# Channel transposes of an image filter moved from TensorE to VectorE, and its w_in copies gathered on ScalarE

### What is the reference?

```python
def _L1_conv_ref(x, w_in, dw_k, fft_filter, w_out):
    P = 8
    x = jnp.einsum('oc,bchw->bohw', w_in, x)            # 32 -> 170 channels
    C2 = x.shape[1]
    xp = x.reshape(b, C2, H // P, P, W // P, P).transpose(0, 1, 2, 4, 3, 5)
    xf = jnp.fft.rfft2(xp.astype(jnp.float32)) * fft_filter
    xp = jnp.fft.irfft2(xf, s=(P, P))                   # a filter on each 8 x 8 patch
    x = xp.transpose(0, 1, 2, 4, 3, 5).reshape(b, C2, H, W)
    y = jax.lax.conv_general_dilated(x, dw_k, window_strides=(1, 1), padding='SAME',
                                     dimension_numbers=('NCHW', 'OIHW', 'NCHW'), feature_group_count=C2)
    hid = C2 // 2                                       # 85
    x1, x2 = (y[:, :hid], y[:, hid:])
    g = jax.nn.gelu(x1, approximate=False) * x2
    return jnp.einsum('oc,bchw->bohw', w_out, g)        # 85 -> 32 channels
...
x = x + _L0_conv_ref(_gn(x), ...)
x = x + _L1_conv_ref(_gn(x), ...)
```

### What does the change do?

The transposes move from PE to VectorE. VectorE's transpose turns each 32 x 32 block over within its group of 32 partitions. For each step it now does two of them: channels 0 to 31 and channels 12 to 43 of each half, for 16 patches, read from `gt` at every 144th float and written to `ct` in SBUF directly. So no copy out of PSUM follows, and `transposed_copy` is gone. A group of 32 partitions of `ct` then holds 32 channels of one half for 32 of a patch's 64 pixels. `w_out_step` therefore works on two blocks of pixels (b) and two blocks of channels (s), which it accumulates, with weights that are zero in the rows of the other pixels and of channels already counted. It has 16 matmul calls in place of 8, and it runs in step v itself, behind w_in. All w_in copies are on ACT, and their loops are reordered: the innermost loop is over a step's four patches, which lie side by side in `U`, and the loop over channels is outside it.

```diff
     select_c = inl(border_select(), "border_select")
-    eye_c = inl(np.tile(np.eye(NV), (2, 1)), "eye2")
     x1v = x1.ap().rearrange("g (b c) (q t) -> (g b) q c t", b=IMG, q=NQUAD)
...
         xn = sb("x1_normed", [P, PXQ])
-        ident = sb("ident2", [P, NV])
         sel = sb("select", [P, NV])
         wi = sb("w_in_t", [P, NCOL])
-        wo = sb("w_out_t", [P, 2, C])
+        wo = sb("w_out_t", [P, 2, 2, C])
         nrm = sb("norm_scale_bias", [P, B, 2])
...
         s_m = sem("gated_done")
-        s_t = sem("transposed")
-        s_te = [sem(f"transposed_copied{i}") for i in range(2)]
+        s_te = sem("transposed")
         s_wo = sem("w_out_done")
...
         NG = NPAIRC // 2
+        SB = 32
         GX = ([(slice(2 * j, 2 * (j + min(5, 32 - j)) - 1, 2), j, min(5, 32 - j)) for j in range(0, 32, 5)]
...
                     sp.dma_start(nrm[C * q:C * q + C, :, :], n2v).then_inc(s_nw, 16)
                 sp.wait_ge(s_z, 1)
-                for odd in range(2):
-                    for x in range(2):
-                        out_half = x ^ odd
-                        g = NT4 * out_half
-                        n = min(NT4, HID - g)
-                        sp.dma_start(wo[NV * x:NV * x + n, odd, :], w_out.rearrange("c o -> o c")[g:g + n, :]).then_inc(s_ow, 16)
+                for h in range(2):
+                    n = min(NT4, HID - NT4 * h) - SB
+                    for b in range(2):
+                        o = NV * h + SB * b
+                        sp.dma_start(wo[o:o + SB, b, 0, :], w_out.rearrange("c o -> o c")[NT4 * h:NT4 * h + SB, :]).then_inc(s_ow, 16)
+                        o += 2 * SB - NT4
+                        sp.dma_start(wo[o:o + n, b, 1, :], w_out.rearrange("c o -> o c")[NT4 * h + SB:NT4 * h + SB + n, :]).then_inc(s_ow, 16)
             sp.dma_start(sel[:, :], select_c.ap()).then_inc(s_ow, 16)
-            sp.dma_start(ident[:, :], eye_c.ap()).then_inc(s_ow, 16)
             for r in range(3):
                 load(1, r)
...
             MS(ct[1][:, :], 0.0)
-            MS(wo[:, :, :], 0.0).then_inc(s_z, 1)
+            MS(wo[:, :, :, :], 0.0).then_inc(s_z, 1)
             pool.wait_ge(s_z, 1)
...
                 last.then_inc(s_xn, 1)
 
-        def w_in_copy(eng, copy, pair, k, v):
-
-            eng.wait_ge(s_w, 2 * (NW * k + v) + pair + 1)
-            o = U.rearrange("p c (q n) -> p q n c", q=NQUAD)[:, 2 * pair:2 * pair + 2, WSTEP * v:WSTEP * v + WSTEP, :]
-            i = ps[:, 4 + 2 * pair:6 + 2 * pair, 0:WSTEP * NCH].rearrange("p q (n c) -> p q n c", c=NCH)
-            copy(o, i).then_inc(s_we[pair], 1)
+        def w_in_copy(pair, k, v):
+
+            nc.scalar.wait_ge(s_w, 2 * (NW * k + v) + pair + 1)
+            o = U.rearrange("p c (q n) -> p q c n", q=NQUAD)[:, 2 * pair:2 * pair + 2, :, WSTEP * v:WSTEP * v + WSTEP]
+            i = ps[:, 4 + 2 * pair:6 + 2 * pair, 0:WSTEP * NCH].rearrange("p q (n c) -> p q c n", c=NCH)
+            nc.scalar.copy(o, i).then_inc(s_we[pair], 1)
 
         def border_copy(eng, copy, part, S):
...
             last.then_inc(s_pe[part], 1)
 
-        def transposed_copy(eng, copy, x, k, v):
-
-            j, r = NW * k + v, slice(NV * x, NV * x + NT4)
-            eng.wait_ge(s_t, j + 1)
-            need(eng, s_wo, j - 1)
-            copy(ct[j % 2][r, :], ps[r, 0:2, :].rearrange("p a b -> p (a b)")).then_inc(s_te[x], 1)
-
         @block.scalar
         def _(act):
...
             for k in range(B + 1):
                 for v in range(NW):
-                    if k < B:
-                        w_in_copy(act, nc.scalar.copy, 0, k, v)
-                    if k > 0:
-                        transposed_copy(act, nc.scalar.copy, 0, k - 1, v)
+                    for pair in range(2):
+                        if k < B:
+                            w_in_copy(pair, k, v)
                 if k < B:
                     border_copy(act, nc.scalar.copy, 0, NSETS * k)
...
                     last.then_inc(s_y, 1)
 
-            def transposes(k, v):
+            def w_out_step(k, v):
 
                 j = NW * k + v
-                if v == 0:
-                    pe.wait_ge(s_m, 2 * NSETS * (k + 1))
-                need(pe, s_te[0], j)
-                need(pe, s_te[1], j)
-                for q in range(NQUAD):
-                    for i in range(2):
-                        for odd in range(2):
-                            n = NPQ * q + WSTEP * v + 2 * i + odd
-                            o = P * q + NV * i
-                            for x in range(2):
-                                r = half(x ^ odd)
-                                last = MM(ps[NV * x:NV * x + NT4, odd, o:o + NV], gt[r, :, n], ident[r, :], start=True, stop=True)
-                last.then_inc(s_t, 1)
-
-            def w_out_step(k, v):
-
-                j = NW * k + v
-                pe.wait_ge(s_te[0], j + 1)
-                pe.wait_ge(s_te[1], j + 1)
+                pe.wait_ge(s_te, j + 1)
                 need(pe, s_r, j - 1)
-                for odd in range(2):
-                    for q in range(NQUAD):
-                        o = ps[C * q:C * q + C, 2 + j % 2, 0:WSTEP * NV].rearrange("p (i s n) -> p s i n", i=2, s=2)[:, odd]
-                        last = MM(o, wo[:, odd, :], ct[j % 2][:, 512 * odd + P * q:512 * odd + P * q + P], start=True, stop=True)
+                t = ct[j % 2].rearrange("p (s n) -> p s n", s=2)
+                for b in range(2):
+                    for s in range(2):
+                        for q in range(NQUAD):
+                            o = ps[C * q:C * q + C, 2 + j % 2, 0:WSTEP * NV].rearrange("p (i b n) -> p b i n", i=WSTEP, b=2)[:, b]
+                            last = MM(o, wo[:, b, s, :], t[:, s, P * q:P * q + P], start=(s == 0), stop=(s == 1),
+                                      skip_group_check=True)
                 last.then_inc(s_wo, 1)
 
-            pe.wait_ge(s_ow, 16 * 6)
+            pe.wait_ge(s_ow, 16 * 9)
             for k in range(B + 1):
                 for v in range(NW):
...
                         w_in_step(k, v, 1)
                     if k > 0:
-                        transposes(k - 1, v)
-                        if v > 0:
-                            w_out_step(k - 1, v - 1)
-                if k > 0:
-                    w_out_step(k - 1, NW - 1)
+                        w_out_step(k - 1, v)
                 if k < B:
                     border(NSETS * k)
...
                 dve.wait_ge(s_g, 2 * S + odd + 1)
                 if s == 0:
-                    need(dve, s_t, NW * k)
+                    need(dve, s_te, NW * k)
                 o = gt.rearrange("p (t s) n -> p t s n", s=2)[:, CUT[s]:CUT[s + 1], odd, :]
                 TT(o, gl[odd][:, 0:n * NPC].rearrange("p (t m) -> p t m", m=NPC),
                    ps[:, 2 * odd + 1, 0:n * NPC].rearrange("p (t m) -> p t m", m=NPC), ALU.mult).then_inc(s_m, 1)
+
+            def transposes(k, v):
+
+                j = NW * k + v
+                if v == 0:
+                    dve.wait_ge(s_m, 2 * NSETS * (k + 1))
+                need(dve, s_wo, j - 1)
+                t = ct[j % 2].rearrange("p (s q i n) -> p s q i n", s=2, q=NQUAD, i=WSTEP)
+                for s in range(2):
+                    first = s * (NT4 - SB)
+                    g = gt[:, first:first + SB, :].rearrange("p t (q i) -> p q i t", q=NQUAD)[:, :, WSTEP * v:WSTEP * v + WSTEP, :]
+                    last = nc.vector.transpose(t[:, s], g)
+                last.then_inc(s_te, 1)
 
             def residual(k, v):
...
             for k in range(B + 1):
                 for v in range(NW):
-                    if k < B:
-                        w_in_copy(dve, TC, 1, k, v)
                     if k > 0:
-                        transposed_copy(dve, TC, 1, k - 1, v)
+                        transposes(k - 1, v)
+                    if k > 0:
                         if v > 0:
                             residual(k - 1, v - 1)
```

### What does the profiler show before the change?

One profiled execution on the slowest core, in us unless ns is written; L12 is line 12 of the kernel. 1 busy time (PEld: TensorE's weight loads), 2 busy tenths in 40 slices (PEclk: granted clock), 3 DMA queues, 4 the chain that ended last, 5 costly groups with the idle time before them and its releaser, 6 DMA issues.

```text
span 3801.1 us, 192863 instructions
## 1 busy us (share of the span) xinstructions
PE 3188.2 (84%) x88198; PEld 2278.3 (60%) x88198; DVE 2054.9 (54%) x4198; ACT 1586.3 (42%) x2217; POOL 252.5 (7%) x274
## 2 busy tenths in 40 slices
PE   5699999999968888888888888888888888888887
PEld 4355555454536666666666666666666666666665
DVE  3365656566524555555555555555555555555554
ACT  1244434343423444444444444444444444444443
POOL 2011111111111000000000000000000000000000
PEclk9999999999976999999999999999999999999999
DMA  6677777787651333333333333333333333333332
GB/s 127 133 169 170 168 169 166 167 174 166 137 70 42 94 84 82 89 95 100 96 78 82 92 103 97 88 78 82 90 99 96 94 78 84 94 100 97 87 81 74
DMA packets 452132, 406.01 MB, mean 107 GB/s; under 512 B 404233, under 2 KB 404539, under 8 KB 447558
## 3 DMA queue, kind: packets, MB, share of 16 engines
q1 hardware_dynamic: 446092, 376.96, 43.0%
q10 hardware_dynamic: 5228, 16.70, 1.2%
HBM read 165.80 MB, written 78.16 MB: 64 GB/s over the span
## 4 chain that ended last, share of the span: by engine, by line
PE 53%; issue 7%; DVE 4%; ACT 3%; DMA 3%; ACTq 1%; SPq 0%; POOL 0%; POOLq 0%
PE ps L1323 12%; PE ps L1305 11%; PE ps L1255 9%; PE ps L1290 9%; PE ps L1273 7%; PE ps L1335 4%; DMA neighbours<-border 3%; DVE gated L1385 2%; ACT gelu L1189 2%; ACTq L1199 1%; DVE channels_first L1173 1%; ACT channels_first L1173 1%; DVE border L1165 1%; SPq L1054 0%; ACT border L1165 0%
## 5 line engine op out<-in xcount | busy, mean ns | idle before, releaser
L449 ACT ACTIVATE hidden<-ps,hidden_scale 128x576 f32<-128x576 f32 x512 | 351.2, 737 | 614.2 <-PE ps L554 614.2
L1385 DVE TENSOR_TENSOR gated<-gelu,ps 128x432 f32<-128x432 f32 (+1 forms) x512 | 290.1, 567 | 548.9 <-ACT gelu L1189 522.4
L1323 PE MATMUL ps<-ident,gated 64*44 64x64 f32 x18432 | 480.2, 246 | 89.8 <-issue 75.3
L1323 PEld LDWEIGHTS ps<-ident,gated 64*44 64x44 f32 x18432 | 425.3, 172 | 136.5 <-issue 90.5
L1165 ACT COPY border<-ps 128x432 f32<-128x432 f32 (+1 forms) x512 | 226.2, 494 | 635.3 <-PE ps L1273 215.5
L1290 PE MATMUL ps<-hidden_patches,channel_tables 64*64 64x144 f32 x11264 | 403.7, 287 | 96.1 <-DVE gated L1385 96.1
L1155 DVE COPY hidden_patches<-ps 128x704 f32<-128x704 f32 x288 | 390.3, 1355 | 160.1 <-PE ps L1255 154.9
L1273 PE MATMUL ps<-hidden_patches,channel_tables 64*64 64x144 f32 x11264 | 403.0, 287 | 86.8 <-DVE border L1165 85.2
L568 PE MATMUL ps<-hidden,taps 128*32 128x288 f32 x6144 | 436.3, 416 | 42.1 <-DMA taps<-conv_tables 27.4
L1155 ACT COPY hidden_patches<-ps 128x704 f32<-128x704 f32 x288 | 394.6, 1370 | 175.7 <-PE ps L1255 175.6
L1255 PE MATMUL ps<-w_in_t,x_normed 32*64 32x88 f32 x18432 | 404.0, 246 | 76.0 <-issue 66.0
(11 more groups left out here) (151 smaller groups left out, 1956.8 us busy)
## 6 DMA issues: line engine op xcount, KB each, us to landing
neighbours<-border SPq DMA_DIRECT2D x1024, 126.8 KB
taps<-conv_tables SPq DMA_DIRECT2D x192, 216.0 KB
x_image<-in_x_dram SPq DMA_DIRECT2D x128, 288.0 KB, 5.7
x<-x_image SPq DMA_DIRECT2D x128, 288.0 KB, 4.8
x_image<-x SPq DMA_DIRECT2D x384, 96.0 KB
out_dram<-x_image SPq DMA_DIRECT2D x384, 96.0 KB, 2.0
x_rows<-in_x_dram SPq DMA_DIRECT2D x512, 60.0 KB
neighbours<-border ACTq DMA_DIRECT2D x1024, 15.8 KB
```

What stands on the lines that cost most here:

```text
L449: A(hid[T % 3][:, 2 * h:2 * h + 2, :, 1:1 + W], ps1[:, 2 * h:2 * h + 2, 0:XB * W].rearrange("p c (k w) -> p c k w", k=XB), ACT.Relu, scale ...
L1323: last = MM(ps[NV * x:NV * x + NT4, odd, o:o + NV], gt[r, :, n], ident[r, :], start=True, stop=True)
L1385: TT(o, gl[odd][:, 0:n * NPC].rearrange("p (t m) -> p t m", m=NPC), ps[:, 2 * odd + 1, 0:n * NPC].rearrange("p (t m) -> p t m", m=NPC), AL ...
```

### How long did it take before?

| | us |
|---|---|
| median of 3 runs | 3818.72 |
| lowest and highest run | 3818.24, 3818.98 |
| the profiled execution | 3803.13 |
| its span | 3801.1 |
| mean granted clock of TensorE, of 1 | 0.977 |
| PE busy in the span | 3188.2 |
| VectorE busy | 2054.9 |
| ACT busy | 1586.3 |

### Did it help?

Faster: a run takes 9.6% less time than it did.

| | before | after |
|---|---|---|
| median, us | 3818.85 | 3455.41 |
| lowest and highest of 4 runs | 3818.24, 3820.83 | 3443.30, 3459.40 |
| the profiled execution | 3803.13 | 3459.40 |
| its span | 3801.1 | 3457.4 |
| mean granted clock, of 1 | 0.977 | 0.953 |

The ratio is 0.9042 with a 95% interval of 0.9017 to 0.9067. The forecast was 3454. That the two medians agree to 1.4 us is partly luck. The profiled executions, against which the sum was made, lie 343.7 us apart where it had 365; before's lies 15.6 under its median and after's 4.0 over, which hides the missing 21.

A forecast was written before the change was run, and what follows sets the result against it. PE was taken to bound the steps: 31 step stretches falling from 38.0 to 26.5 us save 357, image 0 saves 5, the last stretch 3, together 365, giving 3454 us; range 3370 to 3690.

The forecast's parts named there:

- PE bounds the steps, and the change shortens its work: In the w_in/w_out steps PE is last; its time per step falls from 4.06 us to 2.70.
- the lower bound: PE's w_out of 32 matmuls takes at least 1.00 us per step; the forecast used 1.10.
- ACT: ACT takes both reordered w_in copies at 0.75 us each, 1.5 us per step, under PE's 2.70.
- rival 1: ACT's w_in copies stay at 1.37 us and ACT becomes the bound: stretches of 28.9 us, 3533 us, chance 20%.
- VectorE: VectorE's two transposes at 1.03 us each plus the residual take 2.48 us per step, under PE's 2.70.
- rivals 2 and 3: Rival 2: ACT copies 1.7 us or VectorE transposes 1.5, 3664 us, 10%. Rival 3: two-pass transposes of 1.90 us, 3885, 9%.
- The first w_out of an image: PE stands still for 1.9 us in each image, waiting for VectorE's first two transposes.
- The clock allowance: 0.5 us added to each image's step stretch for PE work at a low clock after its halt.
- the last stretch: The steps behind the last image, bound by VectorE at 2.48 us each, fall from 27.4 to 23.9 us.
- the hidden stretches: Each image's border and hidden sets, 43.42 us in the image shown, are left alone by the change.
- The gaps: PE's instruction-fetch pauses in the steps: 0.58 us per 256 instructions, 0.43 per step, eight shares making 3.4 per stretch.
- Costed at nothing: SP's load and store issues, more w_out loads, bigger zeroing on POOL and merged waits: no time added.

The follow-up runs named there:

- e1: The changed kernel with the old loop order of the w_in copies, all still on ACT: 3488.00 us, ratio 0.9153 to the kernel before.
- e2: The kernel before with only the new loop order of the w_in copies, on ACT and VectorE: 3805.15 us, ratio 0.9993 to the kernel before.
- e5: The changed kernel with each transpose reading 512 floats side by side, so the output is wrong: 3392.61 us, ratio 0.8914 to the kernel before.
- e8: The changed kernel with PE's halt at an image's first w_out filled by two 512-column matmuls, 8 instructions: 3414.76 us, ratio 0.8982 to the kernel before.
- e10: e6 with w_out in 8 calls of 256 columns, 160 PE instructions per step instead of 192, output wrong: 3269.36 us, ratio 0.8594 to before.
- e7: The changed kernel with pair 1's w_in of step 0 repeated three times in PE's halt, 192 instructions: 3465.36 us, ratio 0.9101 to the kernel before.
- e9: The changed kernel with pair 1's w_in copy on VectorE, behind the transposes and the residual: 3496.35 us, ratio 0.9192 to the kernel before.
- e4: The changed kernel with w_out issued one step later on PE: 3388.69 us, ratio 0.8895 to the kernel before.
- e6: e4 with two of an image's 18 transposes done earlier, between the last gates of the stretch before: 3380.70 us, ratio 0.8883 to the kernel before.
- e3: The changed kernel with pair 1's w_in copy on VectorE, ahead of the transposes: 4525.50 us, ratio 1.1885 to the kernel before.

### Why was the prediction right, and where sizes were off?

**PE bounds the steps, and the change shortens its work.** Right. The transposes' 1.66 us a step are gone, and PE is followed by itself. From start to next start, as the sum counted, w_in takes the 1.17 us of the forecast and w_out of 32 matmuls 1.01, the lower bound, not 1.10: 0.8 us too much over nine.

**ACT.** Right: 749 ns, so rival 1 did not come. e1 shows what it would have been, and e2 that the order is worth nothing alone. The Trainium skill's Advanced Engine Details and Errata, section Memory Cachelines, spoke against this step. Its SBUF half agrees with the runs (1386 ns against 749 for the copy, 1043 against 684 for the transpose). Its PSUM half, which speaks of matmuls, is not seen in ACT's read: 749 ns with a step of 352 bytes, where the fit to before's plain copies gave 746.

**VectorE.** Right: 1043 ns a transpose, no second pass, so rivals 2 and 3 did not come. The forecast took the write's 1.70 ns per element for the strided read; e5 makes it 684 + 512 x 0.70.

**The first w_out of an image.** Right: a halt of 1.89 us, forecast 1.9.

**The clock allowance is the term that was off.** The sum had 26.1 us without it, and image 18 (from 2448.35), at full clock, took 25.79. It allowed 0.5 us a stretch for a part of the images. e8, which differs in little but the clock, shows 1.45 (27.17 to 25.72), so the term was 0.95 us a stretch too small, 29 us in all. Counted in the granted clocks, 22 of the 31 stretches fell to the 1.2 GHz level within 5 us of their start. The eight stretches that stayed at full clock throughout average 25.69 us, much as e8. The other terms of a stretch were 0.28 us too large, 9 us; the last stretch was 4 us better than forecast, since VectorE's instructions overlap (2.18 us a step there, not 2.48), and the hidden stretches 5 worse. That is the 21 us.

**The gaps are the second term that was off, by a step that does not hold.** The sum had 8 x 0.43 = 3.4 us a stretch, as a fixed pause per 256 instructions. By start times, image 18 has 25.79 - 3.14 - 9 x 1.01 - 8 x 1.17 = 4.2 us of pauses; 25.79 - 21.15 - 1.89 = 2.75 of them are on record as idle. That this 0.8 us too little meets the 0.8 too much of w_out is luck. And e10 and e7 show that the gaps are no fixed pause: 288 instructions less removed nearly all of 3.4 us, 184 more added 1.6, where a fixed pause gives 0.65 and 0.42. They also all but vanish where PE waits for another engine (w_in's issue gaps are 4.8 us in e1, 1.2 in e9) or runs at the lower level, as in the windows shown from 2378.00 on, where PE is busy throughout. This is what a supply of instructions that PE outruns would show, and the stretches of e4, e6 and e7 come to 14.3, 14.3 and 14.2 ns per instruction (24.77 / 1728, 24.64 / 1728, 27.32 / 1920). But a constant rate does not describe it: e10's steps take 160 instructions in 2.17 us, 13.6 ns each, without a pause. The number of instructions is shown to matter by itself; the law of that supply is not, and stays open. The Trainium skill's Runtime: NRT & Kernel Launch, section Instruction fetch mechanics, has the sequencer fetch 256 instructions at a time, mostly hidden. The block agrees (585 - 550 packets for 9216 instructions less). If the gaps are this fetch, it is not hidden for these dense small matmuls; that they are is argued from their spacing, not shown.

**Costed at nothing.** Right within 5 us: border and hidden stretches went from 43.05 to 43.20.

### What carries over to other kernels?

When work moves off the bounding engine, price the wait at the head of each loop together with the clock behind it: here a halt of 1.89 us cost 1.45 more by the clock, and issuing w_out one step later (e4) took back 2.40 of the two. When PE runs many small matmuls, count its instructions as well as its columns, and try the same columns in fewer, larger calls. An engine that both feeds PE and is fed by it needs its order checked for a ring: the same copy cost 33 us a stretch ahead of the transposes (e3), some 12.6 of them PE's longer busy time at the low clock, and 1.5 behind them (e9).

### What did the hardware show that was not expected?

- The halt of 1.89 us has the same length in the images from 2374.86 and 2448.35; the first falls to the 1.2 GHz level for over ten us, the second does not. What decides is not shown.
- With halts of 2.87 us in steps of 6.86 (e3), PE is at 1.2 GHz for 1674 of the 1864 us of the 31 step stretches; over the whole span the mean granted clock is 0.784.
- A step of 352 bytes in a PSUM read cost nothing on either engine: ACT's copy took 746 ns where the forecast's fit to plain copies gave 746, VectorE's 892 (e2) where it gives 158 + 704 x 1.04 = 890.
- A strided SBUF read costs VectorE's transpose 0.70 ns more per element (e5), much what the strided SBUF write cost its copy before (1.70 - 1.04 = 0.66).
